# Four-layer graph network on one core: joining equal keys over all four columns of a group, and issuing a group's four accumulating scatters together

## The chip, the cores and the metric

The kernel runs on one NeuronCore of a Trainium2 chip. The metric is device time in microseconds (us), from the start to the end of one execution. Three runs of the kernel before the change took 4956.37, 4956.4 and 4957.24 us.

## The reference

100,000 nodes carry 32 features each, in fp32. 25,000 edges join them: `src` is random, `dst` is sorted, and many edges share a node. Each of four layers takes h = relu(layernorm(x)) and adds the result of an edge operation to x:

```python
h = jnp.maximum(_layernorm(x, axis=-1), 0.0)
x = x + _L0_gnn_ref(h, ...)   # spline taps per edge, softmax over edges of equal src, sum
x = x + _L1_gnn_ref(h, ...)   # two-layer MLP per edge, maximum over edges of equal dst
x = x + _L2_gnn_ref(h, ...)   # relation bases and a gate per edge, sum over edges of equal dst
x = x + _L3_gnn_ref(h, ...)   # see below
# the last layer:
h = relu(gcn_conv(X, edge_index, W, b, n))          # sum over edges of equal dst, and degrees
e = jnp.abs(h[src] - h[dst]) ** 2
s = segment_sum(e, src); cnt = segment_sum(1, src)  # sum over edges of equal src
return tanh(s / maximum(cnt, 1))
```

What matters here are three sums over edges of equal key: over `dst` in the third layer, over `dst` in the convolution of the fourth, over `src` for the squares of the fourth.

## The kernel before

**Edges and groups.** The edges fill a table of 128 partitions by T = 196 columns (the last partition is padded). G = 4 neighbouring columns are a group; a group is 512 edges, and every edge stage loops over NG = 49 groups. All tables of node values lie in HBM and are read and written by indirect DMAs that GpSimd issues, one for each column: a gather takes 128 rows by a column of indices, an accumulating scatter (an "add") adds 128 rows of a tile to 128 rows of a table.

**Equal keys.** Two edges of one node must not be added by the same DMA, nor by two DMAs that are in flight together, as each reads a row, adds, and writes it back. So TensorE sums the rows of equal keys beforehand. `spread_keys` loads the 4x128 keys of a group into every partition; `equal_keys` (L1208) compares them on VectorE with the keys of the group's own columns and gives 128x128 masks of 0 and 1: `same` for each of the four columns with itself, `cross` for the columns of a pair (column 0 with 1, column 2 with 3). `sum_equal` (L1215) multiplies the masks with the values V into PSUM (`psV`): an even column also takes in the rows of the odd one behind it. ScalarE copies `psV` to a tile `part`. Of all edges of one key within a pair of columns, only the first writes to the node's row; the others are sent to rows of waste (keys from N on, `M.waste`). Which edge is the first is found once, in the second layer: `look_back` (L1015) counts on VectorE, with `scalar_tensor_tensor` and an accumulated output, how many edges ahead in the same column (`rank`, L1024) and in the column before (`before`, L1031, for columns 1 and 3 only) have the same key; `rows_of_pairs` (L1048) turns the counts into the indices `sum_at` and `square_at` at the end of that layer.

**The order on GpSimd.** The layers that add use `gather_and_add` (L1223). For each group, GpSimd waits until the rows of a group some turns back were used (`x_used`), issues the gathers of a group two or three turns ahead, and issues the four adds of the group before. The order of one turn (`adds`, L1232) is written out: half of the gathers; a wait until every earlier add has landed, and one for `part`; the adds of columns 0 and 1; the other half of the gathers; a wait until those two adds have landed; the adds of columns 2 and 3. In the third layer and for the squares a group has 8 gathers, in the convolution 4.

**The stages.** First layer (a softmax with its own state rows, `first_layer`); second layer (`second_layer`); `more_maxima` (a loop that runs only if a key stands more than once in a column); third layer; `conv_edges` (depth 3, 4 gathers); `square_edges` (depth 3, 8 gathers); `last_layer`. In the two stages before the last, `AllNodes` works off the other, dense part: x of all nodes after three layers, in chunks of 128x24 nodes. One chunk takes three groups' time (stages 0, 1 and 2 after the VectorE work of three successive groups), so VectorE, ScalarE and TensorE do edges and chunks by turns in one written order; ScalarE's queue also issues the chunks' loads and stores.

**Order of the second layer, which matters below.** On GpSimd (`chain`) a turn is: gather the state rows (`e_old`) of columns 0 and 1, two gathers (`e_ST`) for a later group, `e_old` of columns 2 and 3, two `e_ST`; scatter the merged rows `e_new` of columns 0 and 1 to `maxes`, two `e_ST`; scatter those of columns 2 and 3, two `e_ST`. On VectorE (`body`, L1069) a turn is: merge the first pair (L983, it waits for `e_old`), add the bias (L1073), begin the next group's states (L988, L990), `look_back`, indices of the maxima, the next group's `shares` (L995 to L1013) and centring, merge the second pair (L983 again), then the next group's norm. The second scatter pair of GpSimd waits for that second merge.

**Reuse of `part`.** There are two tiles. ScalarE copies the sums of group g only after the adds of group g-2 have landed (`landed`), and it does so in program order, between its work for the next group's edges and for the chunk.

Names in the trace: `e_part`, `e_cross` and so on drop the number of the layer, and also the buffer numbers.

Of the kernel before, what the change touches and what calls it, by code (L numbers as in the profile page):

```python
# [6 lines left out]
ALU = mybir.AluOpType  # L7
# [13 lines left out]
NT = NG * P * CR  # L21
SLOTS = 4
# [122 lines left out]
class Memory:  # L145


    def __init__(self, nc, ctx):
# [10 lines left out]
        self.sums = table("sums", [NT, 2 * (F + 1)])  # L159
        self.square_sums = table("square_sums", [NT, F + 1])  # L160
# [7 lines left out]
        self.waste = [sb(f"waste{k}", [P, 1]) for k in range(2)]  # L168
# [121 lines left out]
def first_layer(nc, t, M):  # L290

    with ExitStack() as ctx:
# [164 lines left out]
        def _(pool):  # L457
# [14 lines left out]
            for k in range(2):  # L472
                nc.gpsimd.iota(M.waste[k][:, :], [[0, 1]], base=N + P * k, channel_multiplier=1,
                               allow_small_or_imprecise_dtypes=True)
# [315 lines left out]
def second_layer(nc, t, M):  # L790

    with ExitStack() as ctx:
# [24 lines left out]
        hits = sb("hits", [P, 3 * G, P])  # L817
# [26 lines left out]
        def _(sp):  # L844
# [21 lines left out]

            for g in range(NG):
                body(g, g % 2, g // 2)
            sp.wait_ge(cleared, 16 * NG * 2)
# [105 lines left out]
        def _(dve):  # L975
# [41 lines left out]
            def look_back(g, u, i):  # L1017
# [30 lines left out]
            def rows_of_pairs(k):  # L1048
                s.done(nc.vector.tensor_tensor(again[:, :], M.rank[k][:, :], M.before[k][:, :], ALU.add))
                two = lambda a: a[:, :].rearrange("p (h two) -> p two h", two=2)  # L1050
                for n, w in enumerate(M.waste):
                    s.done(nc.vector.tensor_scalar(two(gap)[:, n, :], two(M.key[k])[:, n, :], w[:, 0:1], -1.0,
# [52 lines left out]
            for k in ("src", "dst"):  # L1105
                rows_of_pairs(k)
# [100 lines left out]

def equal_keys(nc, M, name, g, rows, same, cross):  # L1208
    mine = M.key[name][:, cols(g)]
    nc.vector.tensor_tensor(cross[:, :, :], rows.rearrange("p (h two) k -> p two h k", two=2)[:, 0, :, :],  # L1210
                            rep(mine.rearrange("p (h two) -> p two h", two=2)[:, 1, :], P), ALU.is_equal)
    return nc.vector.tensor_tensor(same[:, :, :], rows, rep(mine, P), ALU.is_equal)


def sum_equal(nc, psV, same, cross, V, width):  # L1215
    for j in range(G):
        first = j % 2 == 0
        last = nc.tensor.matmul(psV[:, j, :], same[:, j, :], V[:, j, 0:width], start=True, stop=not first)  # L1218
        if first:
            last = nc.tensor.matmul(psV[:, j, :], cross[:, j // 2, :], V[:, j + 1, 0:width], start=False, stop=True)  # L1220
# [3 lines left out]
def gather_and_add(nc, pool, wanted, gather_one, sums, at, part, sems, depth):  # L1224
# [7 lines left out]
    def adds(g, ahead):  # L1232
        ahead(0, wanted // 2)
# [907 lines left out]
```

## Time and profile before

| | |
|---|---|
| median of three runs | 4956.4 us |
| the profiled execution | 4955.04 us |
| its span | 4953.3 us |
| TensorE / weight loads busy | 1931.5 us (39%) / 1307.9 us (26%) |
| VectorE busy | 3212.6 us (65%) |
| ScalarE busy | 1211.0 us (24%) |
| GpSimd busy | 3604.4 us (73%) |
| mean DMA traffic | 107 GB/s |
| mean granted clock of TensorE | 0.595 of full speed |

GpSimd (POOL in the rows) is busy while it makes the descriptors of an indirect DMA, not while the data move. Between two such instructions some 0.30 us pass that the profile calls "issue"; an idle time of 0.30 us is therefore no wait. TensorE is PE, its weight loads PEld, VectorE is DVE, ScalarE is ACT.

### The profile page before, as it was taken

Reading aid. Unit: us, or ns where it says so; the run is one execution under the profiler, and the core shown is the slowest. Engines: PE = TensorE matmul, PEld = TensorE weight load, DVE = VectorE, ACT = ScalarE, POOL = GpSimd, SP = SyncE. Lnnn points to the kernel's source line nnn. Section 1 sums busy time; section 2 is a strip of 40 time slices with the busy share of each in tenths; the row PEclk is TensorE's granted clock in tenths of the full one; section 3 lists DMA queues with packets and bytes.
Section 4 is the critical chain, followed back from the end, with each engine's and each line's share of the span. In section 5 each row is a group of like instructions: output and inputs, shape, how many; then the busy total and the mean of one; then the engine's idle time right before and its main releaser. Section 6 shows DMA issues by size and latency. Waiting matters only on the chain. (4 is left out here: it accounts for less than half of the span.)

```text
span 4953.3 us, 32593 instructions
## 1 busy us (share of the span) xinstructions
PE 1931.5 (39%) x6434; PEld 1307.9 (26%) x6434; DVE 3212.6 (65%) x9010; ACT 1211.0 (24%) x2584; POOL 3604.4 (73%) x3172
## 2 busy tenths in 40 slices
PE   1366666671222222215655656333333232223220
PEld 0133333341111111113333333233233122222210
DVE  3477777884555555546666666677777477766765
ACT  0122223331222222212222222222222122222222
POOL 7577777446777777767777787567777678888865
PEclk7677777875555555556666666555555555555555
DMA  7622222222333333323333333455555354445448
GB/s 300 242 79 79 79 79 79 85 74 84 101 99 93 100 101 101 101 56 76 64 61 62 64 64 62 94 137 137 116 135 116 84 118 101 116 104 122 100 90 327
DMA packets 395781, 530.17 MB, mean 107 GB/s; under 512 B 248521, under 2 KB 281210, under 8 KB 380858
## 3 DMA queue, kind: packets, MB, share of 16 engines
q1 hardware_dynamic: 108458, 283.02, 16.7%
q0 software_dynamic: 166208, 97.04, 15.2%
q10 hardware_dynamic: 120912, 148.02, 9.4%
q14 instruction: 151, 1.24, 0.1%
q8 instruction: 52, 0.85, 0.1%
HBM read 337.20 MB, written 190.62 MB: 107 GB/s over the span
## 5 line engine op out<-in xcount | busy, mean ns | idle before, releaser
L1243 POOL DMA_INDIRECT sums<-e_part,sum_at x392 | 646.8, 1650 | 217.6 <-issue 106.3
L1218 PE MATMUL e_psV<-e_V,e_same 128*128 128x33 f32 x1176 | 288.1, 358 | 500.6 <-ACT e_part L1958 353.3
L1377 PE MATMUL e_psB<-e_WB,e_hT 128*128 128x512 f32 x392 | 325.5, 926 | 305.1 <-DVE e_prod L1441 305.1
L1218 PEld LDWEIGHTS e_psV<-e_V,e_same 128*128 128x128 f32 x1176 | 261.8, 286 | 562.1 <-issue 529.4
L1243 POOL DMA_INDIRECT square_sums<-e_part,square_at x196 | 325.2, 1659 | 83.5 <-issue 57.0
L286 PE MATMUL e_psT<-ident,e_h 128*128 128x128 f32 x294 | 107.2, 432 | 685.4 <-ACT e_h L1794 280.0
L585 PE MATMUL e_psX<-e_WB,e_hT 128*128 128x425 f32 x392 | 268.5, 779 | 258.0 <-DVE e_prod L724 234.8
L286 PE MATMUL e_psT<-ident,H 128*128 128x128 f32 x98 | 33.7, 448 | 752.0 <-ACT H L279 752.0
L498 POOL DMA_INDIRECT softmax<-e_new,softmax_at x196 | 193.7, 988 | 181.3 <-DVE e_new L716 131.3
L257 ACT ACTIVATE e_sq<-e_diff 128x256 f32<-128x256 f32 x147 | 61.2, 416 | 925.7 <-DVE e_diff L252 925.7
L888 POOL DMA_INDIRECT maxes<-e_new,max_at x196 | 224.6, 1146 | 76.0 <-issue 59.9
L983 DVE TENSOR_TENSOR e_new<-e_old,kept 128x66 f32<-128x66 f32 x98 | 22.9, 234 | 387.3 <-DMA e_old<-maxes,max_at 387.3
L1780 POOL DMA_INDIRECT e_R<-sums,src_half x196 | 205.7, 1049 | 77.7 <-issue 47.9
L286 PEld LDWEIGHTS e_psT<-ident,e_h 128*128 128x128 f32 x294 | 55.0, 206 | 754.9 <-ACT e_h L1794 284.4
L1929 POOL DMA_INDIRECT e_CS<-sums,src_half x196 | 202.1, 1031 | 68.9 <-issue 47.2
L1336 POOL DMA_INDIRECT e_MX<-maxes,node_src x196 | 195.5, 997 | 71.9 <-issue 49.4
L1931 POOL DMA_INDIRECT e_RD<-sums,node_dst x196 | 200.2, 1021 | 59.7 <-issue 54.3
L484 POOL DMA_INDIRECT X<-in_x_dram,node_src x196 | 194.4, 992 | 67.7 <-issue 65.4
L883 POOL DMA_INDIRECT e_old<-maxes,max_at x196 | 191.5, 977 | 69.1 <-issue 58.8
L484 POOL DMA_INDIRECT X<-in_x_dram,node_dst x196 | 196.3, 1002 | 59.7 <-issue 57.6
L877 POOL DMA_INDIRECT e_ST<-softmax,node_src x196 | 191.1, 975 | 66.3 <-issue 59.1
L877 POOL DMA_INDIRECT e_ST<-softmax,node_dst x196 | 192.2, 980 | 59.8 <-issue 59.1
(306 smaller groups left out, 7492.5 us busy)
## 6 DMA issues: line engine op xcount, KB each, us to landing
H<-softmax ACTq DMA_DIRECT2D x33, 1632.0 KB, 7.2
softmax<-H SPq DMA_DIRECT2D x1, 53312.0 KB, 145.0
e_nA<-maxes ACTq DMA_DIRECT2D x33, 1584.0 KB, 7.9
maxes<-zeros SPq DMA_DIRECT2D x49, 1056.0 KB, 6.1
sums<-zeros SPq DMA_DIRECT2D x49, 528.0 KB, 5.1
e_keys<-keyT_src SPq DMA_DIRECT2D x98, 256.0 KB, 3.7
e_keys<-keyT_dst SPq DMA_DIRECT2D x98, 256.0 KB, 3.3
d_S<-square_sums SPq DMA_DIRECT2D x17, 792.0 KB, 8.8
```

The lines of the kernel that those rows point to most:

```text
L286: last = self.nc.tensor.transpose(psT[:, n, :], rows.rearrange("p a f -> p (a f)"), self.M.ident[:, :])
L484: nc.gpsimd.indirect_dma_start(out=M.X[:, side, c, :], out_offset=None, in_=t["x"], in_offset=rows_at(M.node[("src", "dst")[side]], c)).th ...
L585: nc.tensor.matmul(psX[j % 2][0][:, 0:cut], hT[:, 1, :], w[:, 0:cut], start=True, stop=True)
L877: nc.gpsimd.indirect_dma_start(out=ST[u][:, j, :, :].rearrange("p k w -> p (k w)"), out_offset=None, in_=M.softmax, in_offset=rows_at(M.no ...
L888: nc.gpsimd.indirect_dma_start(out=slots(M.maxes, SLOTS), out_offset=rows_at(M.max_at, G * g + j), in_=new[j // 2][:, j % 2, :], in_offset ...
L1218: last = nc.tensor.matmul(psV[:, j, :], same[:, j, :], V[:, j, 0:width], start=True, stop=not first)
L1243: nc.gpsimd.indirect_dma_start(out=sums, out_offset=rows_at(at, G * g + j), in_=part[g % 2][:, j, :], in_offset=None, compute_op=ALU.add). ...
L1336: return nc.gpsimd.indirect_dma_start(out=MX[u][:, j, :, :].rearrange("p k w -> p (k w)"), out_offset=None, in_=M.maxes, in_offset=rows_at ...
L1377: nc.tensor.matmul(psB[j % 2][:, :, :].rearrange("p f b -> p (f b)"), hT[:, 0, :], WB2[:, j, :, :].rearrange("p f b -> p (f b)"), start=Tr ...
L1780: return nc.gpsimd.indirect_dma_start(out=R[u][:, j, :], out_offset=None, in_=slots(M.sums, 2), in_offset=rows_at(M.src_half[0], G * g + j))
L1929: return nc.gpsimd.indirect_dma_start(out=CS[u][:, j, :], out_offset=None, in_=slots(M.sums, 2), in_offset=rows_at(M.src_half[1], G * g + j))
L1931: return nc.gpsimd.indirect_dma_start(out=RD[u][:, j - G, :, :].rearrange("p k w -> p (k w)"), out_offset=None, in_=M.sums, in_offset=rows ...
```

## The change

1. `equal_keys` makes six cross masks instead of two: columns (0,1), (2,3), (0,2), (0,3), (1,2), (1,3). Two more VectorE comparisons of 128x256 elements for each group.
2. `sum_equal` takes all later columns of the group into each column: six cross matmuls instead of two for each group.
3. `look_back` counts equal keys in all earlier columns of the group: for each of the two keys three instructions over 1, 2 and 3 columns, instead of two over 1 column each. The tile `hits` is smaller and there are six tiles `seen`.
4. Four sets of waste rows instead of two; the tables `sums` and `square_sums` grow by 2x128 rows (`NTS`), which two more DMAs of SyncE clear at the start of the second layer. `rows_of_groups` works out the gap by columns modulo four.
5. `adds` issues all gathers of the turn first, then waits once for all earlier adds and for `part`, and then issues the four adds in a row. The wait between columns 1 and 2 is gone.

```diff
@@ memory and setup
+NTS = NT + 2 * P
-        self.sums = table("sums", [NT, 2 * (F + 1)])
-        self.square_sums = table("square_sums", [NT, F + 1])
+        self.sums = table("sums", [NTS, 2 * (F + 1)])
+        self.square_sums = table("square_sums", [NTS, F + 1])
-        self.waste = [sb(f"waste{k}", [P, 1]) for k in range(2)]
+        self.waste = [sb(f"waste{k}", [P, 1]) for k in range(G)]
@@ second_layer, sync
+            for tab in (M.sums, M.square_sums):
+                sp.dma_start(tab[NT:NTS, :].rearrange("(p a) w -> p (a w)", p=P),
+                             M.zeros[:, 0:2 * tab.shape[1]]).then_inc(cleared, 16)
@@ look_back
                 for n, k in enumerate(("src", "dst")):
-                    for j in (1, 3):
+                    for j in range(1, G):
                         at = one_col(G * g + j)
                         last = nc.vector.scalar_tensor_tensor(
-                            hits[:, 2 * (G + n) + j // 2, :], keys[k][:, u, j - 1, :], M.key[k][:, at], M.ones[:, :],
+                            seen[n][j - 1][:, :, :], keys[k][:, u, 0:j, :], M.key[k][:, at], along(M.ones[:, :], j),
                             ALU.is_equal, ALU.mult, accum_out=M.before[k][:, at])
@@ equal_keys
+CROSSED = ((0, 1), (2, 3), (0, 2), (0, 3), (1, 2), (1, 3))
-    nc.vector.tensor_tensor(cross[:, :, :], rows.rearrange("p (h two) k -> p two h k", two=2)[:, 0, :, :],
+    nc.vector.tensor_tensor(cross[:, 0:2, :], rows.rearrange("p (h two) k -> p two h k", two=2)[:, 0, :, :],
                             rep(mine.rearrange("p (h two) -> p two h", two=2)[:, 1, :], P), ALU.is_equal)
+    for a in range(2):
+        nc.vector.tensor_tensor(cross[:, 2 + 2 * a:4 + 2 * a, :], along(rows[:, a, :], 2), rep(mine[:, 2:4], P), ALU.is_equal)
@@ sum_equal
     for j in range(G):
-        first = j % 2 == 0
-        last = nc.tensor.matmul(psV[:, j, :], same[:, j, :], V[:, j, 0:width], start=True, stop=not first)
-        if first:
-            last = nc.tensor.matmul(psV[:, j, :], cross[:, j // 2, :], V[:, j + 1, 0:width], start=False, stop=True)
+        last = nc.tensor.matmul(psV[:, j, :], same[:, j, :], V[:, j, 0:width], start=True, stop=j == G - 1)
+        for k in range(j + 1, G):
+            last = nc.tensor.matmul(psV[:, j, :], cross[:, CROSSED.index((j, k)), :], V[:, k, 0:width],
+                                    start=False, stop=k == G - 1)
@@ gather_and_add, adds
-        ahead(0, wanted // 2)
+        ahead()
         wait(pool, landed, 16 * G * g)
         pool.nop(nofuse=True)
         pool.wait_ge(part_ready, g + 1)
         pool.nop(nofuse=True)
         for j in range(G):
-            if j == 2:
-                ahead(wanted // 2, wanted)
-                pool.wait_ge(landed, 16 * (G * g + j))
-                pool.nop(nofuse=True)
             nc.gpsimd.indirect_dma_start(out=sums, out_offset=rows_at(at, G * g + j), in_=part[g % 2][:, j, :],
                                          in_offset=None, compute_op=ALU.add).then_inc(landed, 16)
```

How the instructions stand on two engines. First GpSimd in the convolution, before the change (`e_R` are the gathers, `sums<-e_part` the adds):

```order
990 L1243 DMA sums<-e_part,sum_at 200704x33 x2
991 L1780 DMA e_R<-sums,src_half 128x33 x2
992 L1243 DMA sums<-e_part,sum_at 200704x33 x2
993 L1780 DMA e_R<-sums,src_half 128x33 x2
994 L1243 DMA sums<-e_part,sum_at 200704x33 x2
995 L1780 DMA e_R<-sums,src_half 128x33 x2
996 L1243 DMA sums<-e_part,sum_at 200704x33 x2
```

The same place after the change:

```order
946 L1251 DMA sums<-e_part,sum_at 201216x33 x4
947 L1788 DMA e_R<-sums,src_half 128x33 x4
948 L1251 DMA sums<-e_part,sum_at 201216x33 x4
949 L1788 DMA e_R<-sums,src_half 128x33 x4
950 L1251 DMA sums<-e_part,sum_at 201216x33 x4
```

Gathers and adds now come in fours instead of twos; the same number of each is issued. The third layer and the squares have the same form with eight gathers between.

Second, VectorE in a turn of the second layer, before:

```order
2545 L988 TENSOR_REDUCE e_top<-e_ST 128x8
2546 L990 TENSOR_TENSOR e_gaps<-e_ST,e_top 128x32
2547 L1024 SCALAR_TENSOR_TENSOR e_hits,rank_src<-e_keys_src,key_src,lower 128x128 x4
2548 L1024 SCALAR_TENSOR_TENSOR e_hits,rank_dst<-e_keys_dst,key_dst,lower 128x128 x4
2549 L1031 SCALAR_TENSOR_TENSOR e_hits,before_src<-e_keys_src,key_src,ones 128x128 x2
2550 L1031 SCALAR_TENSOR_TENSOR e_hits,before_dst<-e_keys_dst,key_dst,ones 128x128 x2
2551 L1079 TENSOR_SCALAR kept<-e_biased 128x4x32
```

and after the change:

```order
2183 L994 TENSOR_REDUCE e_top<-e_ST 128x8
2184 L996 TENSOR_TENSOR e_gaps<-e_ST,e_top 128x32
2185 L1030 SCALAR_TENSOR_TENSOR e_hits,rank_src<-e_keys_src,key_src,lower 128x128 x4
2186 L1030 SCALAR_TENSOR_TENSOR e_hits,rank_dst<-e_keys_dst,key_dst,lower 128x128 x4
2187 L1037 SCALAR_TENSOR_TENSOR e_seen,before_src<-e_keys_src,key_src,ones 128x128
2188 L1037 SCALAR_TENSOR_TENSOR e_seen,before_src<-e_keys_src,key_src,ones 128x256
2189 L1037 SCALAR_TENSOR_TENSOR e_seen,before_src<-e_keys_src,key_src,ones 128x384
2190 L1037 SCALAR_TENSOR_TENSOR e_seen,before_dst<-e_keys_dst,key_dst,ones 128x128
2191 L1037 SCALAR_TENSOR_TENSOR e_seen,before_dst<-e_keys_dst,key_dst,ones 128x256
2192 L1037 SCALAR_TENSOR_TENSOR e_seen,before_dst<-e_keys_dst,key_dst,ones 128x384
2193 L1085 TENSOR_SCALAR kept<-e_biased 128x4x32
```

Four instructions over 4x128 elements in all became six over 12x128.

## Rows read from the trace of the kernel before

**Rows 1.** Four stages: length; busy us (instructions) of PE, PEld, DVE, ACT, POOL; clock, DMA.

```profile
1149.80:2217.00 1067.20, 235.82 (x931) 188.42 (x931) 546.35 (x2465) 238.42 (x391) 799.33 (x784) 0.52 0.35 97
2225.00:3120.00 895.00, 539.06 (x1764) 333.93 (x1764) 614.69 (x1477) 233.30 (x440) 701.38 (x584) 0.66 0.34 63
3130.00:3890.00 760.00, 260.86 (x1023) 219.50 (x1023) 555.45 (x1389) 188.08 (x471) 533.21 (x393) 0.52 0.52 121
3895.00:4830.00 935.00, 266.60 (x1041) 224.81 (x1041) 654.54 (x1685) 230.76 (x580) 725.04 (x586) 0.51 0.48 109
```

**Rows 2.** Timeline of GpSimd in the third layer: start, duration, idle before.

```profile
2604.15 1.62 POOL L1243 DMA_INDIRECT sums<-e_part,sum_at  x1 [0.30 <-issue]
2606.08 1.57 POOL L1243 DMA_INDIRECT sums<-e_part,sum_at  x1 [0.31 <-issue]
2607.96 1.03 POOL L1336 DMA_INDIRECT e_MX<-maxes,node_src  x1 [0.30 <-issue]
...
2611.89 0.94 POOL L1336 DMA_INDIRECT e_MX<-maxes,node_src  x1 [0.30 <-issue]
...
2615.05 1.78 POOL L1243 DMA_INDIRECT sums<-e_part,sum_at  x1 [0.31 <-issue]
```

**Rows 3.** Timeline of the second layer, one turn from look_back to the second scatter pair.

```profile
1649.64 0.34 DVE L1031 SCALAR_TENSOR_TENSOR e_hits<-e_keys_src,key_src,ones 128x128 f32<-128x128 f32 x1
...
1649.91 0.34 DVE L1031 SCALAR_TENSOR_TENSOR e_hits<-e_keys_src,key_src,ones 128x128 f32<-128x128 f32 x1
...
1657.27 0.22 DVE L983 TENSOR_TENSOR e_new<-e_old,kept 128x66 f32<-128x66 f32 x1
...
1658.28 0.99 POOL L888 DMA_INDIRECT maxes<-e_new,max_at  x1 [0.48 <-issue]
```

**Rows 4.** Timeline of the second layer, the turn after it.

```profile
1673.35 1.22 DVE L1005 TENSOR_TENSOR e_num<-e_ST,e_share 128x1024 f32<-128x1024 f32 x1
...
1673.67 1.77 POOL L888 DMA_INDIRECT maxes<-e_new,max_at  x1 [0.30 <-issue]
...
1677.51 0.22 DVE L983 TENSOR_TENSOR e_new<-e_old,kept 128x66 f32<-128x66 f32 x1
...
1679.60 0.99 POOL L888 DMA_INDIRECT maxes<-e_new,max_at  x1 [0.30 <-issue]
```

**Rows 5.** Timeline of the convolution: comparisons, starts of chunks, last V, last add.

```profile
3153.22 0.32 DVE L1601 TENSOR_REDUCE e_n_top<-H 128x24 f32<-128x96 f32 x1
...
3277.34 0.32 DVE L1601 TENSOR_REDUCE e_n_top<-H 128x24 f32<-128x96 f32 x1
...
3419.17 0.42 DVE L1210 TENSOR_TENSOR e_cross<-e_keys,key_dst 128x256 f32<-128x256 f32 x1
3419.51 0.68 DVE L1212 TENSOR_TENSOR e_same<-e_keys,key_dst 128x512 f32<-128x512 f32 x1
...
3850.63 0.28 DVE L1858 TENSOR_TENSOR e_V<-e_psR,e_factor 128x128 f32<-128x128 f32 x1
3853.12 0.62 PE L1218 MATMUL e_psV<-e_V,e_same 128*128 128x33 f32 x2
...
3880.93 1.54 POOL L1243 DMA_INDIRECT sums<-e_part,sum_at  x1 [0.30 <-issue]
```

**Rows 6.** Waits in the convolution, GpSimd's, VectorE's, ScalarE's: total us, times, longest.

```profile
POOL sums L1243 <- DMA sums<-e_part,sum_at: 80.4, 34, 8.0
...
DVE e_n_dens L1611 <- ACT e_n_fade L1699: 37.8, 13, 4.5
...
ACT e_part L1811 <- DMA sums<-e_part,sum_at: 160.2, 43, 11.1
```

**Rows 7.** Waits of GpSimd in the squares: total us, times, longest.

```profile
POOL square_sums L1243 <- DMA square_sums<-e_part,square_at: 19.1, 6, 4.9
```

**Rows 8.** Waits of GpSimd in the third layer, and its timeline at the end.

```profile
POOL sums L1243 <- ACT e_part L1348: 3.8, 1, 3.8
...
3104.34 1.68 POOL L1243 DMA_INDIRECT sums<-e_part,sum_at  x1 [2.32 <-DMA sums<-e_part,sum_at]
```

More of the change, by code:

```diff
@@ L471, in _ @@
                            allow_small_or_imprecise_dtypes=True)
-            for k in range(2):
+            for k in range(G):
                 nc.gpsimd.iota(M.waste[k][:, :], [[0, 1]], base=N + P * k, channel_multiplier=1,
@@ L816, in second_layer @@
         keys = {k: sb("keys_" + k, [P, 2, G, P]) for k in ("src", "dst")}
-        hits = sb("hits", [P, 3 * G, P])
+        hits = sb("hits", [P, 2 * G, P])
+        seen = [[sb(f"seen{n}{j}", [P, j, P]) for j in range(1, G)] for n in range(2)]
         again4, move4 = sb("again4", [P, G]), sb("move4", [P, G])
@@ L865, in body @@
                 clear_rows(sp, M, (M.sums, M.square_sums), g, cleared)
+            for tab in (M.sums, M.square_sums):
+                sp.dma_start(tab[NT:NTS, :].rearrange("(p a) w -> p (a w)", p=P),
+                             M.zeros[:, 0:2 * tab.shape[1]]).then_inc(cleared, 16)
             for g in range(NG):
                 body(g, g % 2, g // 2)
-            sp.wait_ge(cleared, 16 * NG * 2)
+            sp.wait_ge(cleared, 16 * (NG + 1) * 2)
         @block.gpsimd
@@ L1046, in rows_of_maxima, with rows_of_groups @@
                                                ALU.mult, ALU.add).then_inc(at_ready, 1)
-            def rows_of_pairs(k):
+            def rows_of_groups(k):
                 s.done(nc.vector.tensor_tensor(again[:, :], M.rank[k][:, :], M.before[k][:, :], ALU.add))
-                two = lambda a: a[:, :].rearrange("p (h two) -> p two h", two=2)
+                four = lambda a: a[:, :].rearrange("p (h four) -> p four h", four=G)
                 for n, w in enumerate(M.waste):
-                    s.done(nc.vector.tensor_scalar(two(gap)[:, n, :], two(M.key[k])[:, n, :], w[:, 0:1], -1.0,
+                    s.done(nc.vector.tensor_scalar(four(gap)[:, n, :], four(M.key[k])[:, n, :], w[:, 0:1], -1.0,
                                                    ALU.subtract, ALU.mult))
@@ L1105, in _ @@
             for k in ("src", "dst"):
-                rows_of_pairs(k)
+                rows_of_groups(k)
             s.done(nc.vector.tensor_scalar(gap[:, :], M.pad[:, :], -1.0, 1.0, ALU.mult, ALU.add))
@@ L1252, in gather_and_add @@
             pool.nop(nofuse=True)
-            ahead = lambda a, b: gather_x(n, range(a, b))
+            ahead = lambda: gather_x(n, range(wanted))
         else:
-            ahead = lambda a, b: None
+            ahead = lambda: None
         if live(g - 1):
@@ L1258, in gather_and_add @@
         else:
-            ahead(0, wanted)
+            ahead()
     pool.wait_ge(landed, 16 * G * NG)
@@ L1279, in third_layer @@
         same = sb("same", [P, G, P])
-        cross = sb("cross", [P, G // 2, P])
+        cross = sb("cross", [P, len(CROSSED), P])
         onehot = sb("onehot", [P, G, P])
@@ L1748, in conv_edges @@
         same = [sb(f"same{u}", [P, G, P]) for u in range(2)]
-        cross = [sb(f"cross{u}", [P, G // 2, P]) for u in range(2)]
+        cross = [sb(f"cross{u}", [P, len(CROSSED), P]) for u in range(2)]
         V = [sb(f"V{u}", [P, G, W]) for u in range(2)]
@@ L1895, in square_edges @@
         same = [sb(f"same{u}", [P, G, P]) for u in range(2)]
-        cross = [sb(f"cross{u}", [P, G // 2, P]) for u in range(2)]
+        cross = [sb(f"cross{u}", [P, len(CROSSED), P]) for u in range(2)]
         V = [sb(f"V{u}", [P, G, W]) for u in range(2)]
```

## Prediction

> **What bounds the kernel now.** The two views to read first are the page's busy shares and the busy times by stage. GpSimd leads in the second layer (799 of 1067 us), the third (701 of 895) and the squares (725 of 935); in the convolution VectorE leads, 555 of 760 us against 533 [rows 1]. The share alone misleads, though: the timeline of GpSimd shows that 0.30 us lie between any two of its indirect DMAs, whatever is waited for [rows 2]. Counting them in, GpSimd in the third layer works without a gap: eight gathers of 0.94 to 1.03 us, four adds of 1.57 to 1.78 us, twelve times 0.30. So the next view is the list of waits, and the question for each stage is how much of GpSimd's time goes to waits that this change can remove. It is little: 80.4 us in the convolution in 34 waits [rows 6], 19.1 us in the squares in 6 waits [rows 7], and in the third layer a first wait of 3.8 us for ScalarE and, once the gathers are over, waits of the kind of 2.32 us [rows 8]. In the steady part of the third layer and of the squares the other gathers hide the landing of the adds already.
>
> **Second layer: what is added.** `look_back` runs on VectorE inside a chain that GpSimd waits for: landing of the state rows, first merge, `look_back`, shares, second merge, second scatter pair. Price of the added work: the 128-element instruction follows its like after 0.27 us (1649.64 to 1649.91) [rows 3]; a comparison of 512 elements takes 0.68 us, one of 256 takes 0.42 [rows 5], so 128 further elements cost 0.13 us. Instructions over one, two and three columns then take 0.27, 0.40 and 0.53 us, 2.40 us for both keys, against 4 x 0.27 = 1.08 us now: **+1.32 us a turn**. The slack: in one turn the second merge ends at 1677.73 and the scatter starts at 1679.60, 1.87 us later, GpSimd having no wait [rows 4]. In the turn before it GpSimd did wait (0.48 against 0.30 us) and the scatter came 0.79 us after the merge's end at 1657.49 [rows 3]. So the slack is 1.87 - 0.79 = 1.08 us, and a turn grows by 1.32 - 1.08 = 0.24 us; a few turns have no slack, as that one. 49 x 0.24 = 12 us, and I take **+13 us**, which also holds the half dozen small instructions at the layer's end. Bounds: 0, if one of VectorE's other delays shrinks; above, a two-column or three-column instruction could cost as much as two or three of today's (2 x 6 x 0.27 - 1.08 = 2.16 us), which is 1.08 us a turn, or 53 us.
>
> Why the slack exists is a point of its own. The first scatter of the pair of merges takes 1.77 us, others take 0.99, and beside the long one runs a VectorE instruction over 1024 elements that started 0.32 us before it [rows 4]. GpSimd loses 0.78 us there, and the merge has caught up by that. If that collision goes away, GpSimd arrives earlier and only waits longer: the chain through VectorE sets the turn.
>
> The two clears of SyncE and the two `iota` of the waste rows cost nothing: SyncE does them ahead of loads that are due many turns later, and GpSimd's `iota` lies in the setup, ahead of 128 gathers.
>
> **Third layer.** VectorE gets two more comparisons. A 256-element comparison is followed by the next instruction after 0.34 us (3419.17 to 3419.51) [rows 5], so +0.68 us a turn; VectorE is busy for 615 of 895 us [rows 1], so its time is covered. TensorE gets four matmuls more; the six of today take from 3850.91 (V ready) to 3853.74, 0.47 us each [rows 5], so +1.9 us between V and `part`. In the old order GpSimd reaches the first adds after four gathers, in the new one after eight, 5 us later, so ScalarE's `part` is due later by more than this. GpSimd's own time changes in four places:
> - Fewer changes of kind. The first add after gathers takes 1.62 us and the next 1.57; the first gather after adds takes 1.03 and a later one 0.94 [rows 2]. One change each way less saves about 0.12 us a turn, 49 x 0.12 = **-6 us** (bounds 0 and -7).
> - Collisions with the added comparisons. The add of 1.78 us [rows 2] is 0.21 us longer than its neighbour; about 1 us of comparisons (0.34 and 0.68) runs in that part of the turn. In proportion, 0.68 us more of them cost 0.14 us a turn, **+7 us**. Bounds: nothing, or GpSimd stands still for all 0.68 us, 33 us.
> - The first add waits 3.8 us for ScalarE [rows 8]. Four further gathers now stand ahead of it: **-3.5 us**.
> - After the last gather, groups 46, 47 and 48 each have a wait between their pairs, like that of 2.32 us; 2.0 us beyond the usual 0.30, three times: **-6 us**. The wait between groups stays.
> Sum for the layer: **-8.5 us**.
>
> **Convolution.** Here both engines are close, and that is the step I am least sure of. Chunk turns (three groups) took (3277.34 - 3153.22) / 3 = 41.4 us at the start [rows 5], while GpSimd's lead of three groups lasted. Over all 16 turns, from V of group 0 just ahead of 3153.22 to V of group 48 at 3850.63 [rows 5], they took 697.6 / 16 = 43.6 us. The difference comes from GpSimd by way of ScalarE: ScalarE waits 160.2 us for adds to land before it may reuse `part`, and so VectorE waits 37.8 us for ScalarE's exponentials, in 13 of the 16 turns [rows 6]. With the wait inside a group gone, four gathers (5.3 us with their gaps) cover the landing where two (2.65 us) did; the mean of the 34 waits is 2.4 us [rows 6], so nearly all go. GpSimd then needs about 3 x (4 x 1.35 + 4 x 1.95) = 39.6 us a turn, less than VectorE's 41.4 + 3 x 0.68 = 43.4 us. **VectorE becomes the bound**, and V of group 48 comes at about the same time: 43.4 against 43.6, taken as 0. What is gained lies behind it. Now GpSimd is four groups late at that point: the last add ends at 3880.93 + 1.54 = 3882.5, 31.9 us after V of group 48 starts. With GpSimd ahead only the last group is left: V to the end of today's six matmuls 3.1 us, four more 1.9, ScalarE's copy and the signals about 1, four adds at 1.54 + 0.30 us 7.4: 13.4 us. **-18 us**. Bounds: 0, if GpSimd stays late, and -26 if the bulk loads disturb VectorE's turns less as well.
>
> **Squares.** VectorE is busy for 655 of 935 us, so +0.68 us a turn is hidden. GpSimd: of the six waits for landed adds, 19.1 us [rows 7], one lies between groups; the other five go, 19.1 - 2.3 - 5 x 0.3 = **-15 us**. Fewer changes of kind -6 us, collisions +7 us, as in the third layer. Sum **-14 us**.
>
> **Sum.** 13 - 8.5 - 18 - 14 = -27.5 us. The profiled execution took 4955.0 us, 1.4 below the median of 4956.4, so I expect 4927.5 for its like and **4929 us** for the median. A measurement of this kernel can tell about 0.2%, 10 us, from no change.
>
> **A rule against this change.** A GpSimd DMA is held up by 0.78 us beside a VectorE instruction with two inputs [rows 4]. The Trainium skill, page "SBUF — State Buffer", section "Who interferes with whom", says that VectorE and GpSimd share one pair of ports by an exclusive lock, and that a VectorE instruction with two inputs in SBUF blocks a GpSimd instruction that reads SBUF until it is over. The trace agrees for that scatter only in part (0.78 of 1.22 us), and for the adds hardly (0.21 us beside 1 us of comparisons). By that rule the result would be the second rival's.
>
> **Rivals.**
> - **A, slower: `look_back` sets the second layer.** If the chain through VectorE has no slack in most turns, as in one of those shown [rows 3], each turn grows by the whole 1.32 us: 49 x 1.32 = 65 us instead of 13, total -27.5 + 52 = +24, **4981 us**. It decides the sign from 40 us on, 0.83 us a turn. For it: GpSimd's wait of 0.48 us [rows 3]. Against: the 1.87 us [rows 4]. 13%.
> - **B, slower: added comparisons block GpSimd.** Full blocking costs 2 x 33 us where I have 2 x 7, +52: **4981 us**. Against: 1.78 against 1.57 us. 8%.
> - **C: the convolution gives nothing**, as VectorE's turns become longer than 43.4 us by as much as the tail gives: 4929 + 18 = **4947 us**, on the edge of what can be measured. 14%, half faster, half the same.
> - **D: the added work is free.** `look_back` falls within the slack and nothing collides: -27.5 - 13 - 14 = -54, **4902 us**. 12%.
> - **E: the adds land later in fours**, so that the waits come back before the next group's first add. The change then moves waits and removes none: about **4955 us**. For it: the longest wait is 8.0 us [rows 6], more than four gathers cover. Against: the mean of 2.4. 5%.
> - The forecast: 48%; its own range is 4912 to 4946 us.
>
> **Numbers.** Faster: 0.48 + 0.12 + 0.07 = 0.67. Same: 0.07 + 0.05 = 0.12. Slower: 0.13 + 0.08 = 0.21. The range reaches down past D to 4898 and up to 4966, where the second layer costs its upper bound of 53 us (+40); that leaves A and B at full price outside.
>
> **What would show it.** In the new profile: second layer longer by 10 to 20 us, with GpSimd waiting for the second merge in nearly each turn; steady turns of the third layer at their old length; in the convolution GpSimd's waits for landed adds mostly gone and replaced by waits for V or `part`, VectorE's turns at 43 to 44 us, the last add ending about 13 us after the last V. Wrong would be: turns of the second layer over 22 us (A), adds of 2 us and more in the third layer (B), VectorE's turns over 45 us (C), GpSimd's waits for landed adds as long as before (E).

## The result and the profile after

The changed kernel takes **4899.7 us** (median of 4 runs, 4892.9 to 4901.7), the kernel before beside it 4956.8 us (4 runs, 4956.4 to 4961.1): ratio 0.9879, 95% interval 0.9863 to 0.9894. It is 57 us faster, 1.2%; 27.5 were expected. The profiled execution took 4901.7 us with a span of 4899.9.

Stage by stage, each from the first GpSimd gather of a stage to that of the next one, the squares to the end of their last add, in the profiled executions (us):

| stage | before | after | difference | predicted |
|---|---|---|---|---|
| second layer | 1078.8 | 1104.1 | +25.3 | +13 |
| third layer | 908.5 | 892.8 | -15.7 | -8.5 |
| convolution | 754.8 | 708.0 | **-46.8** | -18 |
| squares | 930.1 | 917.0 | -13.1 | -14 |
| rest | 281.1 | 278.0 | -3.1 | 0 |

The busy shares by stage of the changed kernel (length; busy us and instructions of PE, PEld, DVE, ACT, POOL; granted clock as a share of full speed; DMA) answer to [rows 1]:

```profile
1149.00:2253.00 1104.00, 238.54 (x932) 190.54 (x932) 614.00 (x2673) 238.47 (x391) 805.89 (x784) 0.51 0.35 93
2253.00:3146.00 893.00, 584.38 (x2156) 375.18 (x2156) 647.94 (x1576) 233.34 (x440) 697.49 (x589) 0.69 0.34 63
3146.00:3854.00 708.00, 319.61 (x1415) 281.65 (x1415) 584.72 (x1487) 183.62 (x471) 529.83 (x393) 0.53 0.55 129
3854.00:4771.00 917.00, 346.64 (x1433) 307.26 (x1433) 686.08 (x1783) 227.79 (x579) 725.12 (x588) 0.51 0.50 112
```

VectorE is busy for 65 us more in the second layer ([rows 1] end 12 us before that stage does; over the whole of it the kernel before has 549 us) and for 29 to 33 us more in each later stage. Only the second layer became longer. GpSimd's busy time in the convolution is about what it was (532 us before, 530 after, each over the whole stage); that stage is shorter by waits. GpSimd's waits there, and VectorE's wait for TensorE ahead of V, by the changed profile (total us, times, longest), to be held against [rows 6]:

```profile
POOL sums L1251 <- DMA sums<-e_part,sum_at: 32.2, 17, 2.6
...
POOL sums L1251 <- ACT e_part L1819: 10.8, 8, 3.9
...
DVE H L1865 <- PE e_psR L1832: 53.5, 49, 2.5
```

ScalarE's 160.2 us of waits for landed adds and VectorE's 37.8 us for ScalarE's exponentials are gone. The row of the first instruction of a chunk turn (count; duration in ns, least, median, largest; first and last start) gives VectorE's pace:

```profile
L1609 DVE TENSOR_REDUCE e_n_top<-H x16: 319/321/332, 3161.8 to 3787.1; 128x24 f32<-128x96 f32 x16
```

That is (3787.1 - 3161.8) / 15 = **41.7 us a turn**, where the same row of before (3153.2 to 3806.5) gives 43.55. The end of the stage in the timeline:

```profile
3828.08 0.28 DVE L1866 TENSOR_TENSOR e_V<-e_psR,e_factor 128x128 f32<-128x128 f32 x1
...
3842.85 1.54 POOL L1251 DMA_INDIRECT sums<-e_part,sum_at  x1 [0.30 <-issue]
```

The last add ends 16.3 us after the last V starts; it was 31.9 us.

The second layer after the change, parts of the turn that answers to [rows 3, 4], up to the next first merge:

```profile
1661.26 0.35 DVE L1037 SCALAR_TENSOR_TENSOR e_seen<-e_keys_src,key_src,ones 128x128 f32<-128x128 f32 x1
...
1661.53 0.48 DVE L1037 SCALAR_TENSOR_TENSOR e_seen<-e_keys_src,key_src,ones 128x256 f32<-128x256 f32 x1
...
1661.93 0.61 DVE L1037 SCALAR_TENSOR_TENSOR e_seen<-e_keys_src,key_src,ones 128x384 f32<-128x384 f32 x1
...
1662.47 0.35 DVE L1037 SCALAR_TENSOR_TENSOR e_seen<-e_keys_dst,key_dst,ones 128x128 f32<-128x128 f32 x1
...
1665.85 1.22 DVE L1011 TENSOR_TENSOR e_num<-e_ST,e_share 128x1024 f32<-128x1024 f32 x1
1666.23 1.70 POOL L894 DMA_INDIRECT maxes<-e_new,max_at  x1 [0.30 <-issue]
...
1670.01 0.22 DVE L989 TENSOR_TENSOR e_new<-e_old,kept 128x66 f32<-128x66 f32 x1
...
1671.02 0.99 POOL L894 DMA_INDIRECT maxes<-e_new,max_at  x1 [0.51 <-issue]
...
1679.87 0.23 DVE L989 TENSOR_TENSOR e_new<-e_old,kept 128x66 f32<-128x66 f32 x1 [7.02 <-DMA e_old<-maxes,max_at]
```

The pitches are 0.27, 0.40 and 0.54 us, as priced. The scatter pair after the second merge now starts 0.79 us behind the merge's end with 0.51 us of idle time: the slack is used up. The scatter that is held up beside the 1024-element instruction takes 1.70 us; it is now the second of its pair.

### The profile page after: what moved, and what is told of

It is laid out like the page before. It is cut to its first block and busy times, and to the rows that moved or that the text cites. A ratio compares the mean times of both kernels' runs of the same rounds, so it can differ in the third digit from the quotient of the medians.

```text
span 4899.9 us, 35296 instructions
## 1 busy us (share of the span) xinstructions
PE 2088.3 (43%) x7610; PEld 1477.2 (30%) x7610; DVE 3371.7 (69%) x9504; ACT 1204.7 (25%) x2584; POOL 3596.3 (73%) x3174
## 5 line engine op out<-in xcount | busy, mean ns | idle before, releaser
L1251 POOL DMA_INDIRECT sums<-e_part,sum_at x392 | 631.8, 1612 | 166.3 <-issue 114.3
L1229 PE MATMUL e_psV<-e_V,e_same 128*128 128x33 f32 x1176 | 313.6, 357 | 369.7 <-ACT e_part L1966 324.1
L1231 PE MATMUL e_psV<-e_V,e_cross 128*128 128x33 f32 x1764 | 390.1, 356 | 0.0
L1251 POOL DMA_INDIRECT square_sums<-e_part,square_at x196 | 315.8, 1611 | 72.7 <-issue 58.5
L1231 PEld LDWEIGHTS e_psV<-e_V,e_cross 128*128 128x128 f32 x1764 | 357.3, 281 | 0.0
L894 POOL DMA_INDIRECT maxes<-e_new,max_at x196 | 223.8, 1142 | 93.5 <-issue 66.0
L287 PEld LDWEIGHTS e_psT<-ident,H 128*128 128x128 f32 x98 | 14.2, 205 | 785.5 <-ACT H L280 785.5
```

The lines of the kernel that those rows point to most:

```text
L287: last = self.nc.tensor.transpose(psT[:, n, :], rows.rearrange("p a f -> p (a f)"), self.M.ident[:, :])
L894: nc.gpsimd.indirect_dma_start(out=slots(M.maxes, SLOTS), out_offset=rows_at(M.max_at, G * g + j), in_=new[j // 2][:, j % 2, :], in_offset ...
L1231: last = nc.tensor.matmul(psV[:, j, :], cross[:, CROSSED.index((j, k)), :], V[:, k, 0:width], start=False, stop=k == G - 1)
L1251: nc.gpsimd.indirect_dma_start(out=sums, out_offset=rows_at(at, G * g + j), in_=part[g % 2][:, j, :], in_offset=None, compute_op=ALU.add). ...
```

## Experiments

Stage lengths of all kernels, us, from their profiled executions (the stages bounded as above):

| kernel | second | third | convolution | squares | total, median |
|---|---|---|---|---|---|
| before | 1078.8 | 908.5 | 754.8 | 930.1 | 4956.8 |
| changed | 1104.1 | 892.8 | 708.0 | 917.0 | 4899.7 |
| e1_old_order | 1102.2 | 911.2 | 756.1 | 932.5 | 4997.9 |
| e2_inner_wait | 1104.2 | 994.7 | 812.4 | 1026.4 | 5214.7 |
| e3_late_counts | 1102.9 | 891.3 | 709.2 | 916.2 | 4913.7 |
| e4_late_cross | 1101.4 | 893.1 | 730.4 | 921.2 | 4933.2 |
| e5_four_parts | 1079.1 | 907.3 | 811.6 | 930.8 | 5015.7 |
| e6_twice_compared | 1102.5 | 904.2 | 709.7 | 919.9 | 4919.4 |
| e7_late_counts_gated | 1036.5 | 892.0 | 707.9 | 919.7 | 4846.8 |
| e8_gate_alone | 1096.6 | 892.8 | 710.0 | 918.4 | 4903.1 |
| e9_wait_behind_copy | 1077.2 | 907.4 | 749.3 | 932.1 | 4950.5 |
| e10_six_late | 1048.4 | 893.7 | 709.0 | 915.8 | 4851.0 |

The runs of before beside them had medians of 4960.5 (e1 to e4), 4952.1 (e5 to e7) and 4950.7 us (e8 to e10). Differences of a few us between totals mean nothing. Single stages are steadier: the five kernels that have the changed second layer and no further edit in it took 1101.4 to 1104.2 us there.

**1. Joined keys with the old order of the adds.**

```diff
-        ahead()
+        ahead(0, wanted // 2)
...
         for j in range(G):
+            if j == 2:
+                ahead(wanted // 2, wanted)
+                pool.wait_ge(landed, 16 * (G * g + j))
```

> The changed kernel with GpSimd's order of before in the adds (half the gathers, two adds, half the gathers, a wait, two adds); all the added comparisons, matmuls and counts stay. Theory: the added work costs about 25 us in the second layer (1104 us as in the changed kernel, 1079 before) and little elsewhere, and all of the gain comes from the order of the adds. So the third layer is back at about 908 us, the convolution at 755 to 765, the squares at 930, in all 4975 to 4990 us, slower than before. Rival 1: the six cross masks themselves free something in the convolution; then the convolution stays below 740 us. Rival 2: the added comparisons lie fully on VectorE's path in the convolution; then it takes 755 + 33 = 788 us and the whole over 5000.

Ratio 1.0076 (1.0059 to 1.0093), slower than before. The stages came out close to the forecast; the total is 8 us above its range, and in this profile the second layer starts 6.7 us later than in that of before. All of the gain is in the order of the adds; the comparisons, matmuls and counts cost 23 us in the second layer, 2.7 in the third, 1.3 in the convolution, 2.4 in the squares.

**2. The new order with the wait between columns 1 and 2.**

```diff
         for j in range(G):
+            if j == 2:
+                pool.wait_ge(landed, 16 * (G * g + j))
```

> The changed kernel with the wait for the first two adds put back between columns 1 and 2, but all gathers still ahead of the adds. Nothing then covers that wait: the tails show it at 2.3 us, 2.0 beyond the usual gap, for each group. Theory: third layer and squares, where GpSimd never stands idle, grow by 49 x 2.0 = 98 us each against the changed kernel (893 to about 990, 917 to about 1015); the convolution, where VectorE sets the turn (41.7 us against about 39.6 on GpSimd), grows only by what goes over: GpSimd needs 39.6 + 6 = 45.6 us, so 16 x 3.9 = 62 us and a longer tail, 708 to about 790. In all about 5170 us. Rival: the gain came from the order of gathers and adds alone (fewer changes of kind); then the time stays near 4900 to 4930.

Ratio 1.0511 (1.0493 to 1.0528). The wait costs 102, 104 and 109 us in the three stages (98, 82 and 98 were expected), and the total is 45 us above the forecast. In steady turns of the third layer it is 2.23 us in the middle of the four adds:

```profile
2623.77 1.57 POOL L1254 DMA_INDIRECT sums<-e_part,sum_at  x1 [0.30 <-issue]
2627.57 1.66 POOL L1254 DMA_INDIRECT sums<-e_part,sum_at  x1 [2.23 <-DMA sums<-e_part,sum_at]
```

So the joining over four columns, whose own work gains nothing, is what makes the good order possible.

**3. Half of `look_back` behind the second merge**, to shorten the stretch between the merges to 8.4 us: the ranks of the sources and the `before` counts are made at the end of the turn.

```diff
                 dve.wait_ge(keys_free, g + 2)
-                for n, k in enumerate(("src", "dst")):
-                    for j in range(G):
...
+                ranks(g, u, 1, "dst")
...
                     norm.scale(dve, s, g + 1)
+                if live(g):
+                    look_back_late(g, u)
```

> The changed kernel with the counts that only the layer's end needs (rank of src, before of src and dst) moved behind the norm at the end of VectorE's turn in the second layer, where VectorE waits 7 us for the state rows. Theory: VectorE's chain from first to second merge sets the turn of the second layer (21.6 us); 3.5 us less on it gives the turn back to GpSimd, at 20.6 us without and 21.3 us with the collision beside the 1024-element instruction: second layer 1104 to 1050 to 1080 us, in all 4850 to 4877. Rival: GpSimd loses as much by other collisions with the moved counts as the chain gains; then the second layer stays at 1100.

Missed: the layer stayed at 1102.9 us. The rival named the right length, but not for its reason: GpSimd's busy time in the layer fell by 28 us. The stretch did shrink, but VectorE now frees the key tiles at the end of its turn, and SyncE's next transfers (two of 256 KB, clears of 528 and 264 KB, 1.3 MB in all) start with the gather of the old maxima, just ahead of the first merge. These gathers land after a median of 4.4 us (changed kernel: 2.4), and the first merge starts 6.2 us after the second of them was issued (1674.88 to 1681.09; in experiment 7 2.6 us). Their DMA row (KB left out by the view, median us to landing) and the timeline:

```profile
e_old<-maxes,max_at POOLq DMA_INDIRECT x181, 4.4
```

```profile
1673.78 0.35 SPq L227 DMA_DIRECT2D e_keys_src<-keyT_src  x1
...
1674.88 0.95 POOL L889 DMA_INDIRECT e_old<-maxes,max_at  x1 [0.30 <-issue]
...
1681.09 0.23 DVE L989 TENSOR_TENSOR e_new<-e_old,kept 128x66 f32<-128x66 f32 x1 [7.38 <-DMA e_old<-maxes,max_at]
...
1689.45 0.22 DVE L989 TENSOR_TENSOR e_new<-e_old,kept 128x66 f32<-128x66 f32 x1
...
1690.45 0.99 POOL L894 DMA_INDIRECT maxes<-e_new,max_at  x1 [1.79 <-DVE e_new L989]
```

What was won between the merges is lost ahead of the first. Experiment 7 tests that.

**4. The added comparisons behind VectorE's wait for TensorE** (convolution only):

```diff
-                equal_keys(...).then_inc(keys_free, 1)
+                equal_keys(..., more=False)
                 dve.wait_ge(psR_ready, g + 1)
+                equal_keys_across(...).then_inc(keys_free, 1)
```

> The changed kernel, where in the convolution alone the two added comparisons stand behind VectorE's wait for psR instead of ahead of its waits for ScalarE and TensorE. Theory: ahead of the waits they are mostly hidden (waits of VectorE per chunk turn 5.8 us before, 4.2 after, turn 41.7 instead of 43.4); behind them they cost their full 0.68 us a group: turns of 43.3 to 43.7 us, convolution 708 + 16 x 1.7 = about 735 us, in all about 4925. Rival: VectorE's turn does not set the convolution, or the comparisons cost the same anywhere; then nothing moves.

As the theory has it, though with less than the 27 us that it named: the stage takes 22 us more than in the changed kernel. Its chunk turns, by the same row as above, take (3812.9 - 3165.6) / 15 = 43.15 us, 1.46 more than there:

```profile
L1617 DVE TENSOR_REDUCE e_n_top<-H x16: 315/320/321, 3165.6 to 3812.9; 128x24 f32<-128x96 f32 x16
```

Where the change put them, the comparisons lie for the most part in time that VectorE would have waited.

**5. Four result tiles, old order** (made from the kernel before). ScalarE need not wait for the adds of two turns back:

```diff
-        part = [sb(f"part{u}", [P, G, W]) for u in range(2)]
+        part = [sb(f"part{u}", [P, G, W]) for u in range(4)]
-                    wait(act, landed, 16 * G * (g - 2))
+                    wait(act, landed, 16 * G * (g - 4))
```

> Made from the kernel before: the convolution keeps four result tiles for the chunks' 63 rows instead of two, so ScalarE no longer waits for the adds of the group two turns back before it writes; the adds and GpSimd's own waits for landed packets stay as they were. Theory (GpSimd's own waits for its landings bound the old turn: 39.6 us of issuing and about 4.3 us of waits): the convolution stays at 755 us, between 752 and 758, total 4953 to 4960. Rival (the coupling of ScalarE to the adds' landing bounded the old turn, so that any way of loosening it gives the gain): turns fall to VectorE's 41.5 us, the convolution to 720 to 730 us, total about 4930.

Neither: the stage became 57 us **longer**. GpSimd's waits for landed adds rose from the 80.4 us of [rows 6] to 143.3, and VectorE now waits 123 us for gathers:

```profile
POOL sums L1243 <- DMA sums<-e_part,sum_at: 143.3, 43, 7.8
```

ScalarE's own wait had done a second service. It stands ahead of ScalarE's chunk loads, so these started after adds had landed; without it 2.4 MB of transfers (1584, 396 and 384 KB) start among the adds. The timeline (the loads, and the add that waits):

```profile
3508.77 1.68 POOL L1243 DMA_INDIRECT sums<-e_part,sum_at  x1 [0.30 <-issue]
...
3509.84 0.40 ACTq L1567 DMA_DIRECT2D e_nA<-maxes  x1
...
3519.60 1.62 POOL L1243 DMA_INDIRECT sums<-e_part,sum_at  x1 [6.54 <-DMA sums<-e_part,sum_at]
```

**9. The same, with ScalarE's wait put back behind its copy** instead of ahead of it:

```diff
                     wait(act, landed, 16 * G * (g - 4))
                     copy_out(act, g - 1)
+                    wait(act, landed, 16 * G * (g - 2))
```

> Made from the kernel before with four result tiles in the convolution: ScalarE writes the result tile at once, but waits right behind it for the landing of the adds two turns back, as before, so that its chunk work and its loads of 1.6 MB chunks are again issued after adds have landed. Theory (with four tiles alone the chunk loads were issued among the adds and their landing took up to 9 us, which is where the 57 us came from): the convolution returns to 745 to 760 us, total 4945 to 4965. Rival (four tiles cost something else): it stays above 790 us, total above 4995.

The stage returns to 749.3 us, ratio 0.9998 (0.9988 to 1.0008). So the 57 us came from what ScalarE does too early without the wait; the wait holds back its loads and its chunk work together, and the timeline above speaks for the loads. Writing the result tile earlier gives 5.5 us at most. What this run does not show is that ScalarE's wait for landed adds cost nothing in the kernel before: it is still there, behind the copy, and VectorE still waits for ScalarE's exponentials almost as long as in [rows 6]:

```profile
DVE e_n_dens L1611 <- ACT e_n_fade L1699: 32.9, 13, 3.4
```

**6. The added comparisons made twice** in the third layer of the changed kernel:

```diff
+                for a in range(2):
+                    s.done(nc.vector.tensor_tensor(spare[:, 2 * a:2 * a + 2, :], along(keys[:, u, a, :], 2),
+                                                   rep(M.key["dst"][:, cols(g)][:, 2:4], P), ALU.is_equal))
                 equal_keys(nc, M, "dst", g, keys[:, u, :, :], same, cross).then_inc(keys_free, 1)
```

> Made from the changed kernel: in the third layer VectorE makes the two added comparisons (128 x 256, about 0.2 us each) a second time each turn, into a tile that is not otherwise used there. Theory as the trace of the changed kernel suggests (such comparisons hold GpSimd's DMA issue up for next to nothing): the third layer stays at 893 us within 2, total 4899 to 4903. The collision term of the prediction (0.14 us a turn more, 49 turns): 900 us, total 4907. Full blocking (all 0.35 to 0.7 us of the repeated comparisons added to each turn): 910 to 925 us, total 4920 to 4935.

It took 904.2 us, 11.4 more: the theory missed, and the time is nearest to the collision term, over half as large again, and below full blocking. The gathers of the destinations, beside which the repeated comparisons run, rose from a mean of 950 ns to 1001, 196 x 0.051 = 10 us:

```profile
L1345 POOL DMA_INDIRECT e_MX<-maxes,node_dst x196 | 196.2, 1001 | 59.7 <-issue 59.1 <-DVE e_diff L253 0.6
```

Here 0.68 us of comparisons a turn cost 0.23 us. The rule of the Trainium skill that the prediction weighed (page "SBUF — State Buffer", section "Who interferes with whom": the ports are an exclusive lock, and a VectorE instruction with both inputs in SBUF contends with a GpSimd instruction that reads SBUF) is not refuted by this. The same section says that the order of issue decides who blocks, and the rows agree for the 1024-element instruction: a scatter that starts when 0.90 us of it are left takes 0.78 us more [rows 4], one that starts when 0.84 us are left takes 0.71 us more (1666.23 in the changed kernel), and one that started 0.16 us before it keeps its 0.99 us (1685.11 in experiment 3, the instruction at 1685.27). The prediction compared 0.78 us with the whole 1.22. What the experiment does show is that the added comparisons cost a third of their time, and not all of it.

**7. The late counts of experiment 3 with SyncE's transfers held back** until VectorE has made the rows of the maxima of the turn before:

```diff
                 sp.wait_ge(keys_free, g + 1)
+                wait(sp, at_ready, g)
                 sp.nop(nofuse=True)
```

> Made from the kernel with the late counts in the second layer: SyncE also waits until VectorE has read the gathered edges' attributes of this turn before it spreads the next keys and clears the next accumulator, so that these 1 MB of transfers no longer fire in the microseconds in which the gather of the edges' values is landing. Theory (the merges are short enough now, and only the slower landing of that gather, 4.3 us instead of 2.4, ate the gain): the landing returns to 2.4 to 2.9 us, the second layer falls to 1050 to 1080 us, total 4845 to 4880. Rival (something else fills the turn, such as VectorE's collisions with the issues, wherever the transfers stand): the second layer stays at 1095 to 1110 us, total 4890 to 4910.

(The edit waits for `at_ready`, the rows of the maxima, and not for the attributes that the expectation names.) It came out below the range: 1036.5 us for the layer, 4846.8 us in all, ratio 0.979 (0.9773 to 0.9806). This beats both kernels. The gather lands after 2.4 us again, and GpSimd waits for the second merge in three turns only, the first and two of the last (its waits, and the two merges of a turn):

```profile
e_old<-maxes,max_at POOLq DMA_INDIRECT x196, 2.4
```

```profile
POOL maxes L895 <- DVE e_new L990: 9.3, 3, 5.8
```

```profile
1670.12 0.23 DVE L990 TENSOR_TENSOR e_new<-e_old,kept 128x66 f32<-128x66 f32 x1 [5.87 <-DMA e_old<-maxes,max_at]
...
1678.37 0.22 DVE L990 TENSOR_TENSOR e_new<-e_old,kept 128x66 f32<-128x66 f32 x1
```

In the kernel before, GpSimd waited for that merge in 8 of 49 turns, so there too GpSimd itself set most turns. The steady turn fell from 21.31 to 20.56 us because the 1024-element instruction now runs beside two gathers, of which one begins before it and the other when 0.34 us of it are left, so that no scatter of the first pair is held up any more. The scatters of `maxes` in the layer before, after the change and here (busy us, mean ns, idle us before them):

```profile
L888 POOL DMA_INDIRECT maxes<-e_new,max_at x196 | 224.6, 1146 | 76.0 <-issue 59.9 <-DVE e_new L983 16.1
...
L894 POOL DMA_INDIRECT maxes<-e_new,max_at x196 | 223.8, 1142 | 93.5 <-issue 66.0 <-DVE e_new L989 26.9 <-DMA maxes<-e_new,max_at 0.6
...
L895 POOL DMA_INDIRECT maxes<-e_new,max_at x196 | 194.5, 992 | 68.2 <-issue 57.4 <-DVE e_new L990 9.3 <-DMA maxes<-e_new,max_at 1.5
```

Of the 42 us by which this layer is shorter than in the kernel before, 29 are GpSimd's busy time and 14 its waits.

**8. SyncE's added wait alone**, in the changed kernel.

> Made from the changed kernel: only SyncE's added wait in the second layer (spread of the next keys and clearing held until VectorE has made the rows of the maxima of the turn before), all comparisons where the change has them. Theory (the gain of the gated late counts comes from the shorter stretch between the two merges, and the gate only keeps it from being eaten): this wait alone gives nothing, the second layer stays at 1104 us within 4, total 4896 to 4904. Rival (the place of the 1 MB transfers was the cost all along): the second layer falls by 20 us or more, total below 4880.

The layer took 1096.6 us, 7.5 us less than in the changed kernel where the theory allowed for 4, and the total 4903.1 us, no gain. The rival needed 20 us.

**10. Only the six counts late.**

```diff
             def look_back(g, u, i):
+                ranks(g, u, 0, "src")
                 ranks(g, u, 1, "dst")
             def look_back_late(g, u):
-                ranks(g, u, 0, "src")
```

> Made from the kernel with late counts and gate: the ranks of the sources go back between the two merges, only the counts inside a group (two sets of three comparisons) stay behind the second merge, so the stretch from the first merge to the second is about 9.5 us, between that of the gated kernel (8.5) and that of the kernel before (10.56). Theory (the pair of merges bounds the turn only above some 10 us, below it GpSimd's own issues do): second layer 1037 to 1045 us, total 4842 to 4852. Rival (every microsecond between the merges is paid for): 1036 plus 49 turns of 1 us, 1085 us, total about 4895.

1048.4 us, 3 above the range and 37 below the rival; the total of 4851.0 lies in its range. The steps between the merges are worth little in this kernel while they take less than about 10 us: the stretch grew by 1.1 us (8.31 to 9.43 us between the starts of the merges, medians), and the layer by 12 us, not by 49 or more. Most of that is GpSimd's busy time (770.6 to 779.1 us), not waiting.

## Why the prediction was right or wrong

**The total.** 4899.7 us lies outside the forecast's own range (4912 to 4946) and 2 us inside the wide one (4898 to 4966). The upper end of the wide one does not follow from its reason either: 4929 + 40 is 4969. The gain is twice the forecast: the convolution alone gave 29 us more than forecast, and what the other stages missed by nearly cancels.

**Convolution, -46.8 for -18: the step that failed.** "VectorE becomes the bound" was right, and so was GpSimd's need of 39.6 us (530 us busy over 49 groups are 32.4 us a chunk turn, and 24 times 0.30 us more). Wrong was VectorE's turn, "41.4 + 3 x 0.68 = 43.4 us", taken to leave V of group 48 where it was. The turn measured 41.7. I added three groups' comparisons in full to a turn that itself held waits: VectorE waited 69.1 us in the stage for TensorE before V and waits 53.5 now, and the comparisons stand ahead of that wait. Two runs show it. Experiment 4 moved them behind the wait, and there they cost 22 us. In experiment 1 the first three turns, while GpSimd's lead lasts, take 41.8 us (e_n_top from 3185.96 to 3311.26) where the kernel before took 41.4: 0.4 us for comparisons priced at 2.04. Fifteen turns of 43.55 - 41.69 give 28 us, and the stretch from the last chunk's start to V of group 48 gives 3 more (44.1 to 41.0 us). The tail gave 31.9 - 16.3 = 15.6 us, where I had 18. Rival C, turns over 43.4 us, fell in the other direction. That the order of the adds is the cause is shown by experiments 1 and 2. How much of the old 2.2 us a turn came directly from GpSimd and how much by way of ScalarE's wait for `part` is open: experiment 9 leaves that wait in, and experiment 5, which takes it out, moves the loads as well. Waits for landed adds fell to 32.2 us in 17, not to nearly none, while VectorE was the bound anyway.

**Second layer, +25 for +13.** The mechanism held: GpSimd waits for the second merge in 48 of 49 turns, where it was 8, and the stretch from first to second merge grew by 1.36 us in the median (10.29 to 11.65, start to start). The median turn grew by 0.33 us (21.31 to 21.64), where "1.32 - 1.08 = 0.24" stood. The layer's 25.3 over 49 turns is 0.52, so some turns grew by more; the term "a few turns have no slack" was too small. The layer's first turn and its last two grew by 1.1 to 1.6 us each, a few others are up to 1.7 us over the median, and the five turns of before that took only 20.3 to 20.8 us have no like: none of the steady ones now took under 21.5. Of the 25 us, 17.5 are idle time ahead of the scatters (76.0 to 93.5) and 6.6 GpSimd's busy time (799.3 to 805.9). The upper bound was not needed, and rival A (1.32 us in each turn) fell. One remark beside the sum is not borne out, that without the collision the chain through VectorE would set the turn. By the prediction's own numbers it would not (an estimate: 1.87 - 0.78 is 1.09 us, still over 0.79). In experiments 7 and 10, where the scatters are no longer held up and the chain is shorter, GpSimd's own issues set the turn; the chain of before without the collision was not run.

**Third layer, -15.7 for -8.5.** GpSimd's busy time fell by 10.1 us (707.6 to 697.5 over its three groups of DMAs) and its idle time within the layer by 7.8; 2.2 us more pass before the first gather of the next stage. For busy time I had -6 for fewer changes of kind and +7 for collisions. The adds' mean fell from 1636 to 1590 ns: the comparisons no longer run beside adds but beside gathers. Experiment 1 parts the terms: with the old order the added comparisons cost about 1 us of busy time (708.7 us in all), so the new order gave 11 us, not 6. The collision term was too large beside adds and too small beside gathers, where experiment 6 prices a like pair at 11 us. Of the waits the landed adds fell from 11.5 to 2.3 us, while the wait for ScalarE stayed (3.8 to 4.4), now at the last group, where -3.5 stood.

**Squares, -13.1 for -14.** Nearly right by its parts as well: idle time ahead of the adds went from 83.5 to 72.7 us, waits for landed adds in it from the 19.1 of [rows 7] to 4.8, and busy time from 727.5 to 725.1 us, where 1 us more stood.

**The added work** outside the second layer was forecast as hidden but for collisions, and experiment 1 agrees: 6.4 us over three stages. Rival B needed 52 us more. Rival E needed adds that land later; the waits fell instead. Rival D named a total near the one measured (4902) for another reason, free counts in the second layer, and these were not free.

## What to carry to other kernels

A turn that was measured already holds its waits; before a new piece of work is added to it in full, look whether a wait stands behind it on the same engine. A wait, or the place at which a buffer is set free, can have a second service: it decides when bulk transfers start, and moving it can cost more than it gains (experiments 3 and 5, both mended by a wait, 7 and 9). Where accumulating scatters must wait for one another, making rows distinct over a whole group is worth its extra comparisons only together with an order that puts gathers over the landing.

## What the runs showed of the hardware

- The gather of the old maxima (128 rows) lands after 2.4 us in the median, and after 4.4 us when four transfers of 1.3 MB in all start with it (experiments 7 and 3).
- An accumulating scatter takes 1.54 us of GpSimd back to back.
- Beside the two-input VectorE instruction of 1024 elements, which takes 1.22 us, a GpSimd issue that starts after it is held up for nearly all that is left of it: a scatter of 0.99 us takes 1.77 with 0.90 us left and 1.70 with 0.84 left, and in experiment 7 a gather of 0.95 us takes 1.16 with 0.34 left (1675.09, the instruction starts at 1674.21). One that starts 0.16 us before it takes 0.99 us (experiment 3). Beside 0.7 us of comparisons with broadcast keys the cost was about 0.2 us.
